# A routed expert layer whose turned tiles go through SBUF transfers instead of TensorE

## The chip, the cores and the metric

The kernel runs on one core of a Trainium2 chip. The metric is the device time of one execution in microseconds (us). Engines are named as in the profile: PE is TensorE (PEld its weight load), DVE is VectorE, ACT is ScalarE, POOL is GpSimd, SP is SyncE. Transfers issued from SP, POOL and ACT run in the queues q1, q0 and q10 of the same 16 DMA engines.

## The reference, cut to what matters

The input is 4 x 1024 rows of 1024 numbers, and a context of 4 x 1024 x 512. First comes a cross attention whose result is added to the input; then a mixture of eight experts, two for each row, and a shared expert. The change touches only the routed experts.

```python
x = x + _L0_xattn_ref(_layernorm(x), ctx_1024, Wq, bq, Wk, bk)
xt = _layernorm(x).reshape(4096, 1024)
scores = sigmoid(xt @ gate_w.T)
_, sel = top_k(scores + expert_bias, 2)
order = argsort(sel.reshape(-1), stable=True)
routed_in = xt[order // 2] * scores_sorted[:, None]
h = silu(ragged_dot(bf16(routed_in), w1t, group_sizes))      # 1024 -> 704
h = h * ragged_dot(bf16(routed_in), w3t, group_sizes)        # 1024 -> 704
routed_out = ragged_dot(h, w2t, group_sizes)                 # 704 -> 1024
shared = silu(xt @ sw1.T) * (xt @ sw3.T) @ sw2.T
out = x + shared.at[order // 2].add(routed_out)
```

## The kernel before, in words

The five engine programs are written out by hand, each a fixed list of instructions with waits on semaphores. Attention, the shared expert's first product and the routing come first; then the routed stage, 71 tiles (`ET`) of 128 rows, ordered by expert; then the shared expert's second product and the sum.

The rows that the routing has put in order lie in DRAM (`rows_d`). `load_g` (L502) brings a tile's 128 x 1024 bf16 rows into SBUF by a transposing transfer on SP's queue, into a ring of `GR` = 7 buffers, `GD` = 6 tiles ahead; it waits until the first product that read the buffer has ended. An expert's weights lie in one of three buffers (`EBUF`): an upper part (for the first product, 1024 x 1408) and a lower one (for the second, 768 x 1024, the last 64 rows zeros). POOL loads them: `load_up` (L643) in two transfers of 1408 KB, `load_down` (L650) in one of 1536 KB. From the fourth expert on, `load_up` waits until the last first product (`p_ru`) of the expert whose buffer it takes, and `load_down` until its last second product (`p_dn`). `loaded` tells TensorE by `g_w` when each part has landed. The load of the first expert follows the first `GD` input transfers.

A tile passes four steps:

- `routed_up` (L1579), the first product: 24 matmuls, the tile's rows as TensorE's loaded weights, into three PSUM banks that the next tile uses again. It waits until both halves of the product before have been read out (`v_rh`).
- `routed_silu` on ACT (L894) and `routed_product` on DVE (L1303), in two halves, give `rh`, 128 x 704 units in bf16, padded to 768 columns.
- `ht_turn` (L1603), the turn: six TensorE transposes of 128 x 128 into PSUM; `ht_out` (L1296) copies them on DVE into `ht`, one of two buffers.
- `routed_down` (L1591), the second product: 12 matmuls with `ht` as loaded weights. Halves of its result are taken out by ACT (`y_left`) and DVE (`y_right`), and stored from ACT's queue (`store_y`).

TensorE's order is: first product of tile t, second product of tile t - 1, turn of tile t (L1617 to L1624):

```python
routed_up(t, place, up_loaded)
if t >= 1:
    routed_down(t - 1, *before)
ht_turn(t)
```

SP's list for the stage (L544) is the input transfer of tile t + 6, and at t = 3 six raw transfers of the shared expert's second weights (`wd_raw`, 512 KB each). ACT and DVE split those into a high and a low part in tiles 10 to 15 (`wd_high`, `wd_low`), and DVE computes the rows of the results' gather (`slots`) from tile 20 on.

Of the kernel before, what the change touches and what calls it, by code (L numbers as in the profile page):

```python
# [16 lines left out]
P = 128  # L17
# [20 lines left out]
GROUP = 512  # L38
GR = 7
GD = 6  # L40
NG = TOK // GROUP
# [7 lines left out]
EBUF = 3  # L49
# [7 lines left out]
class Sems:  # L57


    def __init__(self, ctx, nc):  # L60
# [3 lines left out]
        def ring(name, n):  # L64
# [39 lines left out]
        self.p_ru, self.a_sil, self.v_rh = one("p_ru"), one("a_sil"), one("v_rh")  # L104
        self.p_ht, self.v_ht, self.p_dn, self.a_y, self.v_y, self.d_y = (
            one("p_ht"), one("v_ht"), one("p_dn"), one("a_y"), one("v_y"), ring("d_y", 2))
        self.c_pad, self.g_turn = one("c_pad"), one("g_turn")
# [8 lines left out]
class Mem:  # L116


    def __init__(self, nc, ctx):
# [132 lines left out]
        self.gt = [rt(f"gt{p}", [P, DC, P], BF16) for p in range(GR)]  # L252
        self.rh = [rt(f"rh{p}", [P, HC * P], BF16) for p in (0, 1)]
        self.ht = [rt(f"ht{p}", [P, HC, P], BF16) for p in (0, 1)]
        rl = region("rl", a1 + 57344, 7168)
# [23 lines left out]
def build(nc, x, xt, ctxt, wqk, bqk, gate_w, ebias, w13, w2, sw13, sw2, out):  # L279
# [10 lines left out]
    with ExitStack() as ctx:  # L290
# [81 lines left out]
        def sync_program(eng):  # L372
# [166 lines left out]
            def load_h0(t):  # L539
                if t >= 3:  # L540
                    eng.wait_ge(s.v_hl, 2 * (t - 2))
                eng.dma_start(m.h0[t % 3][:], h_d[0][:, :, t * P:(t + 1) * P]).then_inc(s.d_h0[t % 3], 16)

            for t in range(ET):  # L544
                if t + GD < ET:
                    load_g(t + GD)
                if t == 3:
                    for k in range(3):
                        eng.wait_ge(s.d_h[k], stored(NB * ITEMS - 3 + k))
                    for c in range(HC):  # L550
                        eng.dma_start(m.wd_raw[:, c], sw2[c]).then_inc(s.d_wd, 16)
                if t == 40:
                    eng.wait_ge(s.v_wd, HC + 1)
                    for n in range(3):
                        load_h0(n)
# [39 lines left out]
        def gpsimd_program(eng):  # L595
# [45 lines left out]


            def load_up(k, e):  # L643
                buf = (k + 2) % EBUF
                for cs in (slice(0, DC // 2), slice(DC // 2, DC)):
                    eng.dma_start(m.w_up[buf][:, cs, :],
                                  w13[bass.ds(e, 1)][:, :, cs, :].rearrange("o p c n -> p (o c) n")).then_inc(
                                      s.d_wup[buf], 16)

            def load_down(k, e):  # L650
                buf = (k + 2) % EBUF
                eng.dma_start(m.w_down[buf], w2[bass.ds(e, 1)].rearrange("o p c n -> p (o c) n")).then_inc(
                    s.d_wdn[buf], 16)

# [18 lines left out]

            def loaded(k):
                eng.wait_ge(s.d_wup[(k + 2) % EBUF], 32 * (k // EBUF + 1))
                eng.sem_inc(s.g_w, 1)  # L676
                eng.wait_ge(s.d_wdn[(k + 2) % EBUF], 16 * (k // EBUF + 1))
                eng.sem_inc(s.g_w, 1)

            for p in (0, 1):  # L680
                eng.memset(m.rh[p][:, HID:HC * P], 0.0).then_inc(s.c_pad, 1)
# [4 lines left out]
            for k in range(E):  # L686
                if k >= EBUF:
                    last = eng.value_load(m.ends[0:1, k - EBUF:k - EBUF + 1], min_val=1, max_val=ET)
                e = expert_of(k)
                if k >= EBUF:  # L690
                    eng.wait_ge(s.p_ru, last)
                    eng.sem_inc(s.g_turn, 1)
                elif k >= 1:
                    eng.wait_ge(s.p_ru, 2)
                load_up(k, e)
                if k >= EBUF:
                    eng.wait_ge(s.p_dn, last)
                    eng.sem_inc(s.g_turn, 1)
                load_down(k, e)
                loaded(k)  # L700

# [13 lines left out]
        def scalar_program(eng):  # L715
# [212 lines left out]
            for t in range(ET):  # L928
                routed_silu(t)
                if t >= 1:  # L930
                    y_left(t - 1)
                    store_y(t - 1)
                if 10 <= t < 10 + HC:
                    wd_high(t - 10)
                if 60 <= t < 63:
                    hidden_high(t - 60)
            y_left(ET - 1)
            store_y(ET - 1)

# [5 lines left out]
        def vector_program(eng):  # L945
# [349 lines left out]

            def ht_out(t):  # L1296
                eng.wait_ge(s.p_ht, t + 1)
                if t >= 2:
                    eng.wait_ge(s.p_dn, t - 1)
                eng.tensor_copy(m.ht[t % 2][:].rearrange("p c n -> p (c n)"),  # L1300
                                m.pd[:, 1].bitcast(BF16)[:, 0:HC * P]).then_inc(s.v_ht, 1)

            def routed_product(t):  # L1303
                if t >= 2:
                    eng.wait_ge(s.p_ht, t - 1)
                ups = (m.pc[:, 1, REST:2 * REST], m.pa[:, 0])
                for i, cols in enumerate(PARTS):
                    eng.wait_ge(s.a_sil, 2 * t + i + 1)
                    eng.tensor_tensor(m.rh[t % 2][:, cols], m.sil[:, cols], ups[i], ALU.mult).then_inc(s.v_rh, 1)  # L1309

# [25 lines left out]
            for t in range(ET):  # L1336
                if t >= 1:
                    ht_out(t - 1)
                routed_product(t)
                if t >= 1:  # L1340
                    y_right(t - 1)
                if 10 <= t < 10 + HC:
                    wd_low(t - 10)
                if 20 <= t < 20 + E + 2:
                    next(slot_steps)
                if 60 <= t < 63:
                    hidden_low(t - 60)
            ht_out(ET - 1)
            y_right(ET - 1)
# [21 lines left out]
        def tensor_program(eng):  # L1371
# [219 lines left out]
            def routed_down(t, place, down_loaded):  # L1591
                eng.wait_ge(s.g_w, down_loaded)
                eng.wait_ge(s.v_ht, t + 1)
                if t >= 1:
                    eng.wait_ge(s.a_y, t)
                    eng.wait_ge(s.v_y, t)
                for c in range(HC):
                    for i in (0, 1):
                        ins = eng.matmul(m.pb[:, i], m.ht[t % 2][:, c, :],  # L1599
                                         m.we[:, bass.ds(place + (DC * 2 * HID + c * D + i * 512), 512)], start=c == 0, stop=c == HC - 1)  # L1600
                ins.then_inc(s.p_dn, 1)

            def ht_turn(t):  # L1603
                eng.wait_ge(s.v_rh, 2 * (t + 1))
                if t >= 1:
                    eng.wait_ge(s.v_ht, t)
                else:
                    eng.wait_ge(s.c_pad, 2)
                to = m.pd[:, 1].bitcast(BF16)
                for c in range(HC):  # L1610
                    ins = eng.transpose(to[:, c * P:(c + 1) * P], m.rh[t % 2][:, c * P:(c + 1) * P], m.ident_b[:])  # L1611
                ins.then_inc(s.p_ht, 1)

            eng.wait_ge(s.v_plan, PLAN)
            eng.wait_ge(s.v_hs, NB * ITEMS - 1)
            eng.wait_ge(s.a_x2t, NT)
            for t in range(ET):  # L1617
                place, up_loaded, down_loaded = plan_of(t)
                routed_up(t, place, up_loaded)
                if t >= 1:  # L1620
                    routed_down(t - 1, *before)
                ht_turn(t)
                before = place, down_loaded
            routed_down(ET - 1, *before)  # L1624

# [74 lines left out]
```

## Time and profile before

| what | us |
|---|---|
| median of 3 runs (lowest to highest) | 1847.36 (1846.89 to 1847.47) |
| the profiled execution: its time | 1847.13 |
| its span, first to last instruction | 1845.5 |
| TensorE busy (98% of the span) | 1817.0 |
| VectorE busy (43%) | 787.7 |
| ScalarE busy (29%) | 539.7 |
| GpSimd busy (11%) | 199.4 |
| TensorE's granted clock, mean, as a share of full speed | 0.997 |
| DMA: moved, mean rate | 299.83 MB, 162 GB/s |

A busy share says how long an engine had an instruction, not whether the end waited for it. Matmuls are pipelined: an instruction's duration is longer than the distance to the next one, so blocks are measured from start to start. Times in the rows are from the span's start. A landing is the time from a transfer's issue to its semaphore.

### The profile page before, as it was taken

How to read it: one execution, taken by the hardware profiler on the slowest of the kernel's cores; microseconds unless marked ns; L12 is line 12 of the kernel's file. 1: busy time of each engine (PE TensorE's matmuls, PEld its weight loads, DVE VectorE, ACT ScalarE, POOL GpSimd, SP SyncE). 2: the span in 40 equal slices, each digit the busy share in tenths (PEclk: the TensorE clock that was granted, in tenths of full speed). 3: DMA queues.
4: the chain of work that ended last, by engine and by line, in shares of the span. 5: the costliest groups of instructions: out<-in, count | busy, mean ns of one | idle time of the engine just before them, and what ended most of it. 6: DMA issues, size and time to landing. Idle time of an engine off the chain costs nothing.

```text
span 1845.5 us, 25872 instructions
## 1 busy us (share of the span) xinstructions
PE 1817.0 (98%) x8823; PEld 1315.2 (71%) x8823; DVE 787.7 (43%) x1361; ACT 539.7 (29%) x742; POOL 199.4 (11%) x310
## 2 busy tenths in 40 slices
PE   8899999999999999999999999999999999999999
PEld 6678888888877778778778655555555555688887
DVE  5665666666633322223234123433222223365655
ACT  5644444444324323333242012211111122111110
POOL 0101111011101101110112000000000000122221
PEclk9999999999999999999999999999999999999999
DMA  7445644447634443343245896542567762487785
GB/s 241 163 156 186 194 156 158 156 149 230 211 117 165 139 139 103 113 148 114 99 137 181 168 252 144 122 111 69 123 140 164 166 148 64 152 268 257 243 269 182
DMA packets 198615, 299.83 MB, mean 162 GB/s; under 512 B 86112, under 2 KB 128224, under 8 KB 194528
## 3 DMA queue, kind: packets, MB, share of 16 engines
q1 hardware_dynamic: 173136, 205.10, 36.9%
q0 software_dynamic: 15136, 74.46, 15.6%
q10 hardware_dynamic: 10224, 18.62, 2.7%
q8 instruction: 82, 1.34, 0.3%
q14 instruction: 37, 0.30, 0.1%
HBM read 207.69 MB, written 107.48 MB: 171 GB/s over the span
## 4 chain that ended last, share of the span: by engine, by line
PE 93%; DMA 2%; issue 2%; DVE 2%; ACT 1%; SPq 1%; POOL 0%; POOLq 0%; ACTq 0%; DVEq 0%
PE ps_a L1515 12%; PE ps_c L1587 12%; PE ps_b L1515 10%; PE ps_b L1599 10%; PE ps_a L1441 9%; PE ps_b L1441 9%; PE ps_a L1587 7%; PE ps_a L1641 3%; PE ps_d L1641 3%; PE ps_b L1641 3%; PE ps_c L1641 3%; PE ps_d L1415 3%; PE ps_c L1409 2%; PE ps_d L1611 1%; PE ps_a L1383 1%
## 5 line engine op out<-in xcount | busy, mean ns | idle before, releaser
L1587 PE MATMUL ps_c<-we,rt_gt 128*128 x1136 | 309.2, 354 | 2.0 <-POOLq L676 1.4
L1515 PE MATMUL ps_a<-xt,wu 128*128 128x512 f32 x1152 | 266.1, 390 | 0.0
L1515 PEld LDWEIGHTS ps_a<-xt,wu 128*128 128x128 f32 x1152 | 215.6, 188 | 44.7
L1515 PE MATMUL ps_b<-xt,wu 128*128 128x512 f32 x960 | 223.8, 392 | 0.0
L1587 PE MATMUL ps_a<-we,rt_gt 128*128 x568 | 216.0, 380 | 0.0
L1515 PEld LDWEIGHTS ps_b<-xt,wu 128*128 128x128 f32 x960 | 180.6, 189 | 38.0
L1599 PE MATMUL ps_b<-we,rt_ht 128*128 x852 | 195.5, 379 | 1.5 <-DVE rt_ht L1300 1.1
L1587 PEld LDWEIGHTS ps_c<-we,rt_gt 128*128 128x128 bf16 x1136 | 111.1, 98 | 96.9 <-issue 5.0
L1599 PEld LDWEIGHTS ps_b<-we,rt_ht 128*128 128x128 bf16 x852 | 83.3, 98 | 98.3 <-issue 2.1
L900 ACT ACTIVATE rl_sil<-ps_c 128x192 f32<-128x192 f32 (+1 forms) x142 | 58.1, 461 | 311.9 <-PE ps_a L1587 311.9
L1309 DVE TENSOR_TENSOR rt_rh<-rl_sil,ps_c 128x192 bf16<-128x192 f32 x71 | 25.1, 354 | 283.3 <-ACT rl_sil L900 283.3
L1441 PE MATMUL ps_b<-att,rows_xh 128*128 128x512 f32 x512 | 141.0, 395 | 0.0
L1441 PE MATMUL ps_a<-att,rows_xh 128*128 128x512 f32 x512 | 140.9, 394 | 0.0
L1441 PEld LDWEIGHTS ps_a<-att,rows_xh 128*128 128x128 f32 x512 | 94.1, 188 | 18.2
L1441 PEld LDWEIGHTS ps_b<-att,rows_xh 128*128 128x128 f32 x512 | 94.1, 188 | 18.1
L1587 PEld LDWEIGHTS ps_a<-we,rt_gt 128*128 128x128 bf16 x568 | 55.6, 98 | 61.6 <-issue 0.9
L710 POOL DMA_INDIRECT late_yd<-y_d,keep_slot_all x64 | 62.7, 980 | 249.0 <-DVE late_xd L1356 137.1
L1356 DVE TENSOR_TENSOR late_xd<-late_xd,late_yd 128x1024 f32<-128x1024 f32 x64 | 78.1, 1221 | 12.7 <-DMA late_yd<-y_d,keep_slot_all 11.5
L1098 DVE TENSOR_TENSOR xt<-last_st,xt 128x512 fp32r<-128x512 f32 x56 | 38.0, 692 | 104.0 <-ACT xt L842 103.8
L1315 DVE CAST rl_y<-ps_b 128x512 bf16<-128x512 f32 x71 | 49.1, 691 | 77.3 <-PE ps_b L1599 76.0
L1441 PE MATMUL ps_b<-att,rows_xl 128*128 128x512 f32 x256 | 80.4, 390 | 0.0
L1441 PE MATMUL ps_a<-att,rows_xl 128*128 128x512 f32 x256 | 80.4, 390 | 0.0
(227 smaller groups left out, 2372.6 us busy)
## 6 DMA issues: line engine op xcount, KB each, us to landing
we<-in_w POOLq DMA_DIRECT2D x16, 1408.0 KB, 15.4
y_d<-rl_y ACTq DMA_DIRECT2D x71, 256.0 KB, 2.9
rows_xraw<-in_xt SPq DMA_DIRECT2D x32, 512.0 KB, 4.6
rows_xr<-in_x SPq DMA_DIRECT2D x32, 512.0 KB, 3.6
x_d<-rows_xr SPq DMA_DIRECT2D x32, 512.0 KB, 3.5
xt_d<-rows_x2t SPq DMA_DIRECT2D x32, 512.0 KB, 3.6
hid_xo<-x_d SPq DMA_DIRECT2D x32, 512.0 KB, 4.9
late_xd<-x_d SPq DMA_DIRECT2D x32, 512.0 KB, 5.0
```

Of the source, the lines that this page charges most:

```text
L710: eng.indirect_dma_start(m.yd[t % 3][:, k], None, y_d, bass.IndirectOffsetOnAxis(ap=m.slot_all[:, k, t:t + 1], axis=0)).then_inc(s.d_yd[t ...
L900: eng.activation(m.sil[:, cols], gates[i], ACT.Silu).then_inc(s.a_sil, 1)
L1098: eng.tensor_tensor(low, m.st2[n % 3][:], high.bitcast(F32), ALU.subtract).then_inc(s.v_s2, 1)
L1315: eng.tensor_copy(m.y[t % 2][:, 512:], m.pb[:, 1]).then_inc(s.v_y, 1)
L1356: eng.tensor_tensor(m.xd[t % 4][:], m.xd[t % 4][:], m.yd[t % 3][:, k], ALU.add).then_inc(s.v_s, 1)
L1409: ins = eng.matmul(energies(u)[:, h], q, kb[:, hl, h * 512:(h + 1) * 512], start=first, stop=last)
L1415: ins = eng.transpose(m.pd[:, c // 4, (c % 4) * P:(c % 4 + 1) * P], src[:, c * P:(c + 1) * P], m.ident_f[:])
L1441: ins = eng.matmul(o[:, h], x[t % 2][:, c, :], m.att[b % 2][:, hl, c, h * 512:(h + 1) * 512], start=first and c == 0, stop=last and c == D ...
L1515: ins = eng.matmul(bank[:, i], m.wu[k][:, hw, c, :], xb[:, hx, c, :], start=first and c == 0, stop=last and c == DC - 1)
L1587: ins = eng.matmul(to, m.gt[t % GR][:, c, :], m.we[:, bass.ds(place + (c * 2 * HID + first), cols)], start=c == 0, stop=c == DC - 1)
L1599: ins = eng.matmul(m.pb[:, i], m.ht[t % 2][:, c, :], m.we[:, bass.ds(place + (DC * 2 * HID + c * D + i * 512), 512)], start=c == 0, stop=c ...
L1641: ins = eng.matmul(to[:, i], h[:, c, :], w[:, c, i * 512:(i + 1) * 512], start=n == 0, stop=n == len(passes) - 1)
```

## The change

The turn is no longer TensorE's. `turn_h`, on SP, transposes `rh` into `ht` by a transfer from SBUF to SBUF when the product is ready; both have three buffers (`HR`). TensorE's order becomes first product of t, second product of t - 2, and the results' copies and stores follow two tiles behind. `ht_turn`, `ht_out` and their semaphores go; `routed_down` waits for the transfer (`d_ht`), and `routed_product` for the transfer that read its buffer three tiles before. The input ring has five buffers and is filled four tiles ahead. The lower weights come in two transfers of 768 KB; except for the first expert they are issued after the two upper ones have landed, so that no more than two are in flight. The six `wd_raw` transfers go out one at every second tile from 12 to 22; the splits move to tiles 30 to 35, the `slots` steps to 38 to 47.

```diff
--- before.py
+++ after.py
@@ -36,8 +36,9 @@
 DMA_RING = 8192
 KEEP = 7392
 GROUP = 512
-GR = 7
-GD = 6
+GR = 5
+GD = 4
+HR = 3
 NG = TOK // GROUP
 NU = 2 * NG
 BLK = 512
@@ -102,8 +103,8 @@
         self.d_wup, self.d_wdn, self.g_w = ring("d_wup", EBUF), ring("d_wdn", EBUF), one("g_w")
         self.d_g = ring("d_g", GR)
         self.p_ru, self.a_sil, self.v_rh = one("p_ru"), one("a_sil"), one("v_rh")
-        self.p_ht, self.v_ht, self.p_dn, self.a_y, self.v_y, self.d_y = (
-            one("p_ht"), one("v_ht"), one("p_dn"), one("a_y"), one("v_y"), ring("d_y", 2))
+        self.d_ht, self.p_dn, self.a_y, self.v_y, self.d_y = (
+            ring("d_ht", HR), one("p_dn"), one("a_y"), one("v_y"), ring("d_y", 2))
         self.c_pad, self.g_turn = one("c_pad"), one("g_turn")
 
         self.d_h0 = ring("d_h0_", 3)
@@ -250,8 +251,8 @@
         self.apart = apart // 2
         rt = region("rt", w + 24576, 20480)
         self.gt = [rt(f"gt{p}", [P, DC, P], BF16) for p in range(GR)]
-        self.rh = [rt(f"rh{p}", [P, HC * P], BF16) for p in (0, 1)]
-        self.ht = [rt(f"ht{p}", [P, HC, P], BF16) for p in (0, 1)]
+        self.rh = [rt(f"rh{p}", [P, HC * P], BF16) for p in range(HR)]
+        self.ht = [rt(f"ht{p}", [P, HC, P], BF16) for p in range(HR)]
         rl = region("rl", a1 + 57344, 7168)
         self.y = [rl(f"y{p}", [P, D], BF16) for p in (0, 1)]
         self.sil = rl("sil", [P, HID], F32)
@@ -541,14 +542,23 @@
                     eng.wait_ge(s.v_hl, 2 * (t - 2))
                 eng.dma_start(m.h0[t % 3][:], h_d[0][:, :, t * P:(t + 1) * P]).then_inc(s.d_h0[t % 3], 16)
 
+            def turn_h(t):
+                if t == 0:
+                    eng.wait_ge(s.c_pad, HR)
+                eng.wait_ge(s.v_rh, 2 * (t + 1))
+                if t >= HR:
+                    eng.wait_ge(s.p_dn, t - HR + 1)
+                eng.dma_start(m.ht[t % HR][:], m.rh[t % HR][:], transpose=True).then_inc(s.d_ht[t % HR], 16)
+
             for t in range(ET):
                 if t + GD < ET:
                     load_g(t + GD)
-                if t == 3:
+                turn_h(t)
+                if t == 12:
                     for k in range(3):
                         eng.wait_ge(s.d_h[k], stored(NB * ITEMS - 3 + k))
-                    for c in range(HC):
-                        eng.dma_start(m.wd_raw[:, c], sw2[c]).then_inc(s.d_wd, 16)
+                if 12 <= t < 12 + 2 * HC and t % 2 == 0:
+                    eng.dma_start(m.wd_raw[:, (t - 12) // 2], sw2[(t - 12) // 2]).then_inc(s.d_wd, 16)
                 if t == 40:
                     eng.wait_ge(s.v_wd, HC + 1)
                     for n in range(3):
@@ -640,6 +650,7 @@
             def load_up(k, e):
                 buf = (k + 2) % EBUF
                 for cs in (slice(0, DC // 2), slice(DC // 2, DC)):
@@ -649,8 +660,10 @@
 
             def load_down(k, e):
                 buf = (k + 2) % EBUF
-                eng.dma_start(m.w_down[buf], w2[bass.ds(e, 1)].rearrange("o p c n -> p (o c) n")).then_inc(
-                    s.d_wdn[buf], 16)
+                for cs in (slice(0, HC // 2), slice(HC // 2, HC)):
+                    eng.dma_start(m.w_down[buf][:, cs, :],
+                                  w2[bass.ds(e, 1)][:, :, cs, :].rearrange("o p c n -> p (o c) n")).then_inc(
+                                      s.d_wdn[buf], 16)
 
             def expert_of(k):
                 return eng.value_load(m.order[0:1, k:k + 1], min_val=0, max_val=E - 1)
@@ -671,13 +684,7 @@
                         m.dsp[t % 2 * TOPK + k][:], None).then_inc(s.d_dsp[t % 2 * TOPK + k], 16)
 
 
-            def loaded(k):
-                eng.wait_ge(s.d_wup[(k + 2) % EBUF], 32 * (k // EBUF + 1))
-                eng.sem_inc(s.g_w, 1)
-                eng.wait_ge(s.d_wdn[(k + 2) % EBUF], 16 * (k // EBUF + 1))
-                eng.sem_inc(s.g_w, 1)
-
-            for p in (0, 1):
+            for p in range(HR):
                 eng.memset(m.rh[p][:, HID:HC * P], 0.0).then_inc(s.c_pad, 1)
             for t in range(GD):
                 eng.wait_ge(s.d_g[t], 16)
@@ -693,11 +700,17 @@
                 elif k >= 1:
                     eng.wait_ge(s.p_ru, 2)
                 load_up(k, e)
+                if k == 0:
+                    load_down(k, e)
+                eng.wait_ge(s.d_wup[(k + 2) % EBUF], 32 * (k // EBUF + 1))
+                eng.sem_inc(s.g_w, 1)
                 if k >= EBUF:
                     eng.wait_ge(s.p_dn, last)
                     eng.sem_inc(s.g_turn, 1)
-                load_down(k, e)
-                loaded(k)
+                if k >= 1:
+                    load_down(k, e)
+                eng.wait_ge(s.d_wdn[(k + 2) % EBUF], 32 * (k // EBUF + 1))
+                eng.sem_inc(s.g_w, 1)
 
 
             eng.wait_ge(s.d_y[0], nth(ET - 1, 2))
@@ -927,15 +940,16 @@
 
             for t in range(ET):
                 routed_silu(t)
-                if t >= 1:
-                    y_left(t - 1)
-                    store_y(t - 1)
-                if 10 <= t < 10 + HC:
-                    wd_high(t - 10)
+                if t >= 2:
+                    y_left(t - 2)
+                    store_y(t - 2)
+                if 30 <= t < 30 + HC:
+                    wd_high(t - 30)
                 if 60 <= t < 63:
                     hidden_high(t - 60)
-            y_left(ET - 1)
-            store_y(ET - 1)
+            for t in (ET - 2, ET - 1):
+                y_left(t)
+                store_y(t)
 
 
             for t in range(3, NT):
@@ -1293,20 +1307,13 @@
                         plan()
 
 
-            def ht_out(t):
-                eng.wait_ge(s.p_ht, t + 1)
-                if t >= 2:
-                    eng.wait_ge(s.p_dn, t - 1)
-                eng.tensor_copy(m.ht[t % 2][:].rearrange("p c n -> p (c n)"),
-                                m.pd[:, 1].bitcast(BF16)[:, 0:HC * P]).then_inc(s.v_ht, 1)
-
             def routed_product(t):
-                if t >= 2:
-                    eng.wait_ge(s.p_ht, t - 1)
+                if t >= HR:
+                    eng.wait_ge(s.d_ht[t % HR], nth(t - HR, HR))
                 ups = (m.pc[:, 1, REST:2 * REST], m.pa[:, 0])
                 for i, cols in enumerate(PARTS):
                     eng.wait_ge(s.a_sil, 2 * t + i + 1)
-                    eng.tensor_tensor(m.rh[t % 2][:, cols], m.sil[:, cols], ups[i], ALU.mult).then_inc(s.v_rh, 1)
+                    eng.tensor_tensor(m.rh[t % HR][:, cols], m.sil[:, cols], ups[i], ALU.mult).then_inc(s.v_rh, 1)
 
             def y_right(t):
                 eng.wait_ge(s.p_dn, t + 1)
@@ -1334,18 +1341,16 @@
 
             slot_steps = slots()
             for t in range(ET):
-                if t >= 1:
-                    ht_out(t - 1)
                 routed_product(t)
-                if t >= 1:
-                    y_right(t - 1)
-                if 10 <= t < 10 + HC:
-                    wd_low(t - 10)
-                if 20 <= t < 20 + E + 2:
+                if t >= 2:
+                    y_right(t - 2)
+                if 30 <= t < 30 + HC:
+                    wd_low(t - 30)
+                if 38 <= t < 38 + E + 2:
                     next(slot_steps)
                 if 60 <= t < 63:
                     hidden_low(t - 60)
-            ht_out(ET - 1)
+            y_right(ET - 2)
             y_right(ET - 1)
 
 
@@ -1590,38 +1595,28 @@
 
             def routed_down(t, place, down_loaded):
                 eng.wait_ge(s.g_w, down_loaded)
-                eng.wait_ge(s.v_ht, t + 1)
+                eng.wait_ge(s.d_ht[t % HR], nth(t, HR))
                 if t >= 1:
                     eng.wait_ge(s.a_y, t)
                     eng.wait_ge(s.v_y, t)
                 for c in range(HC):
                     for i in (0, 1):
-                        ins = eng.matmul(m.pb[:, i], m.ht[t % 2][:, c, :],
+                        ins = eng.matmul(m.pb[:, i], m.ht[t % HR][:, c, :],
                                          m.we[:, bass.ds(place + (DC * 2 * HID + c * D + i * 512), 512)], start=c == 0, stop=c == HC - 1)
                 ins.then_inc(s.p_dn, 1)
-
-            def ht_turn(t):
-                eng.wait_ge(s.v_rh, 2 * (t + 1))
-                if t >= 1:
-                    eng.wait_ge(s.v_ht, t)
-                else:
-                    eng.wait_ge(s.c_pad, 2)
-                to = m.pd[:, 1].bitcast(BF16)
-                for c in range(HC):
-                    ins = eng.transpose(to[:, c * P:(c + 1) * P], m.rh[t % 2][:, c * P:(c + 1) * P], m.ident_b[:])
-                ins.then_inc(s.p_ht, 1)
 
             eng.wait_ge(s.v_plan, PLAN)
             eng.wait_ge(s.v_hs, NB * ITEMS - 1)
             eng.wait_ge(s.a_x2t, NT)
+            before = []
             for t in range(ET):
                 place, up_loaded, down_loaded = plan_of(t)
                 routed_up(t, place, up_loaded)
-                if t >= 1:
-                    routed_down(t - 1, *before)
-                ht_turn(t)
-                before = place, down_loaded
-            routed_down(ET - 1, *before)
+                if t >= 2:
+                    routed_down(t - 2, *before[0])
+                before = (before + [(place, down_loaded)])[-2:]
+            routed_down(ET - 2, *before[0])
+            routed_down(ET - 1, *before[1])
 
 
             def second(t):
```

## Rows read from the trace of the kernel before

**Rows 1.** Page, the chain that ended last, share of the span by engine.

```profile
...
PE 93%; DMA 2%; issue 2%; DVE 2%; ACT 1%; SPq 1%; POOL 0%; POOLq 0%; ACTq 0%; DVEq 0%
```

**Rows 2.** Timeline of tiles: start us, us, engine, line, tile, count, idle before.

```profile
...
1264.45 2.75 PE L1599 MATMUL ps_b<-we,rt_ht 128*128 x12
...
1265.50 0.69 DVE L1309 TENSOR_TENSOR rt_rh<-rl_sil,ps_a 128x512 bf16<-128x512 f32 x1
...
1267.04 0.50 PE L1611 MATMUL ps_d<-keep_ident_b,rt_rh 128*128 128x128 bf16 x6
...
1267.37 0.54 PE L1587 MATMUL ps_c<-we,rt_gt 128*128 x2
...
1272.12 2.75 PE L1599 MATMUL ps_b<-we,rt_ht 128*128 x12
```

**Rows 3.** Line L1611 alone, whole run: ns min/median/max, first and last start.

```profile
...
L1611 PE MATMUL ps_d<-keep_ident_b,rt_rh x426: 219/219/229, 1048.3 to 1590.3; 128*128 128x128 bf16 x142
```

**Rows 4.** Timeline, TensorE at the start of the routed stage.

```profile
...
1039.81 0.61 PE L1515 MATMUL ps_b<-xt,wu 128*128 128x512 f32 x2
1041.78 0.55 PE L1587 MATMUL ps_c<-we,rt_gt 128*128 x2 [1.35 <-POOLq L676]
...
1046.32 0.38 PE L1587 MATMUL ps_a<-we,rt_gt 128*128 x1
1048.33 0.51 PE L1611 MATMUL ps_d<-keep_ident_b,rt_rh 128*128 128x128 bf16 x6 [1.63 <-DVE rt_rh L1309]
1049.49 0.55 PE L1587 MATMUL ps_c<-we,rt_gt 128*128 x2 [0.65 <-issue]
```

**Rows 5.** Timeline, the end of the routed stage.

```profile
...
1588.53 0.69 DVE L1309 TENSOR_TENSOR rt_rh<-rl_sil,ps_a 128x512 bf16<-128x512 f32 x1
...
1591.63 2.76 PE L1599 MATMUL ps_b<-we,rt_ht 128*128 x12 [1.06 <-DVE rt_ht L1300]
```

**Rows 6.** One stretch: us, busy per engine, granted clock, DMA share, GB/s.

```profile
...
1050.20:1053.70 3.50, 3.50 (x11) 1.36 (x9) 0.00 (x0) 0.00 (x0) 0.00 (x0) 0.51 0.56 113
```

**Rows 7.** Line L506 from 1303 to 1304: one input transfer, undisturbed.

```profile
...
DMA to landing us min/median/max: 3.5/3.5/3.5
```

**Rows 8.** DMA queues, 1303.68 to 1307.5: packets, MB, share of 16 engines.

```profile
...
q1 hardware_dynamic: 1056, 0.26, 39.1%
```

**Rows 9.** Page, DMA issues: count, KB each, median us to landing.

```profile
...
we<-in_w POOLq DMA_DIRECT2D x16, 1408.0 KB, 15.4
```

**Rows 10.** Timeline of GpSimd's queue: weight loads of the second, third, fifth expert.

```profile
...
1056.73 1.09 POOL L646 DMA_DIRECT2D we<-in_w  x2 [31.37 <-PE ps_a L1587]
...
1084.53 1.09 POOL L646 DMA_DIRECT2D we<-in_w  x2 [26.13 <-issue]
...
1319.12 1.10 POOL L646 DMA_DIRECT2D we<-in_w  x2 [127.25 <-PE ps_a L1587]
1329.38 0.53 POOL L652 DMA_DIRECT2D we<-in_w  x1 [9.16 <-PE ps_b L1599]
```

**Rows 11.** Line L646, the two transfers issued at 1319.12 and 1319.65.

```profile
...
DMA to landing us min/median/max: 10.2/13.7/17.2
```

**Rows 12.** Line L652, the transfer issued at 1329.38.

```profile
...
DMA to landing us min/median/max: 16.3/16.3/16.3
```

**Rows 13.** Line L506, the input transfer issued beside them at 1319.4.

```profile
...
DMA to landing us min/median/max: 27.3/27.3/27.3
```

**Rows 14.** DMA queues while those weights are in flight, 1321 to 1336.

```profile
...
q0 software_dynamic: 271, 2.76, 88.2%
...
q1 hardware_dynamic: 232, 0.06, 2.8%
```

**Rows 15.** DMA queues when they are through, 1344 to 1347.

```profile
...
q1 hardware_dynamic: 1723, 0.43, 103.6%
```

**Rows 16.** Timeline of SyncE's queue: input transfers ahead of the stage, and blocked.

```profile
...
1008.68 10.96 SPq L506 DMA_TRANSPOSE rt_gt<-rows_d  x6
...
1085.45 31.68 SPq L506 DMA_TRANSPOSE rt_gt<-rows_d  x2
```

## The prediction, made before the changed kernel was run

> **What bounds the kernel now.** The chain of waits is read first: TensorE holds 93% of it [rows 1], so a change pays only where it takes time off TensorE or makes it wait. The timeline then gives the order inside the stage that the change touches, the 71 routed tiles. A tile is three blocks back to back: the second product of the tile before, from 1264.45; the turn, from 1267.04; the next tile's first product, from 1267.37 to 1272.12 [rows 2]. That is 2.59 + 0.33 + 4.75 = 7.67 us, with nothing between. The product of the two halves on VectorE ends at 1266.19, 1.74 us after the first product behind it, and 0.85 us ahead of the turn that waits for it. TensorE idles only at the stage's edges [rows 4, 5]. The span of the profiled execution is 1845.5 us, its time 1847.1, the median of the runs 1847.4; the sum is made against 1847.1.
>
> The second view is the DMA queues around a weight load, since the turn becomes a transfer. An undisturbed input transfer, itself a transposing one, lands 3.5 us after its issue [rows 7]. It is 1056 records on SyncE's queue, 32 of them not data by its 0.26 MB [rows 8], so 1024 of 256 bytes, 64 on each of 16 engines. The one issued at 1319.4, beside weights, lands after 27.3 us, at 1346.7 [rows 13]; the last weight transfer, of 1329.38, lands at 1345.7 [rows 10, 12]. While weights are in flight SyncE's queue passes 232 records and GpSimd's 271 [rows 14], one for one, although a weight record is some forty times larger: in 15 us 14.5 small records per engine. When the weights are through, 1723 pass in 3 us [rows 15]. So a transposing transfer beside weights lands about 1.0 us behind them.
>
> **The change, part by part.**
>
> *The turn leaves TensorE.* 426 matmuls are 71 turns of six [rows 3]. 69 lie in the dense flow: 69 x 0.33 = 22.8 us. With the turn gone the next first product starts where the turn did, and the product it needs is 0.85 us earlier, so that cover holds. VectorE loses its copy of the turned tile too; that is worth nothing, it isn't the bound.
>
> *The edges.* Four input transfers instead of six stand ahead of the first weight load: 2 x 10.96 / 6 = 3.7 us earlier [rows 16]. TensorE's earlier work ends at 1040.42 and the stage starts at 1041.78 [rows 4]: 1.3 us gained. The first product of tile 0 ends at 1046.53 (1041.78 + 4.75) and that of tile 1 starts at 1049.49, 2.96 us lost. Now tiles 1 and 2 both wait for a product with no second product between, 2 x 1.8 = 3.6: 0.6 us more. At the end the last second product starts at 1591.63, 1.56 us after the one before it ends (1589.22 - 1.74 + 2.59 = 1590.07) [rows 5]; with two second products still to run, the last transfer has 1589.22 + 3.5 = 1592.7 against 1592.66, so 1.5 gained. Sum of the gains: 22.8 + 1.3 - 0.6 + 1.5 = 25.0 us.
>
> *The new wait, in the steady flow.* A transfer for tile t is issued when the product is ready, 1.74 us after its first product. It is wanted two second and two first products after that same end, 2 x (2.59 + 4.75) = 14.68 us. The cover is 12.9 us: ample for 3.5 us, short beside weights. No row shows such a transfer from SBUF; by size it is 768 records, 48 per engine, and I price it as the input transfer. Lower bound 3.5 us, upper bound 27.3 us [rows 7, 13].
>
> Take the load of 1319.12. Six tiles of 7.67 after 1272.12, the first product that releases it ends at 1318.2; the weights leave 0.9 us later and the turned tile's transfer at 1319.9, behind them. By one record for one, 16 weight records per engine (2816 KB in 11,264-byte pieces, the size by the program's slices) let about 16 of its 48 pass. The two upper transfers land at 1319.65 + 17.2 = 1336.85 [rows 11], the turned tile 1.0 us later, 1337.85. It is wanted at 1318.2 + 14.7 = 1332.9. TensorE waits 5.0 us, with all its later work queued behind.
>
> The lower halves now wait for the upper ones to land and for the second product that stands still, so there is a pause of some us in which SyncE's queue drains (at 1723 in 3 us, two turned and one input transfer need about 4.5 us). The lower halves then take 1345.7 - 1336.85 = 8.8 us, less than the cover of 12.9: 0 to 1 us more, counted as 0. Eight loads (16 upper transfers [rows 9]) less the first three leave five: 5 x 5.0 = 25.0 us.
>
> *TensorE's clock.* After idling 1.63 and 0.65 us the granted clock falls to 0.51, the lower of its two levels, for 3.5 us [rows 4, 6], which loses 1.7 us. A wait of 5 us should do the same: 5 x 1.7 = 8.5, bounds 0 and 8.5.
>
> *The start.* The second and third expert's weights follow each other with short pauses. Tile 1's first product ends about 1053.5 (1040.5 + 4.75 + 1.8 + 4.75, and 1.7 at the lower clock); the load leaves 0.9 later, its upper part lands at 1054.4 + 0.5 + 17.2 = 1072.1, the turn of tile 1 at 1073.1. TensorE wants it at 1067.4: 5.7 us. The lower part lands near 1083.3 (8.8 and an estimated 2.4 of pause), tile 2's turn by 1084.3, wanted at 1080.5: 3.8 us. The third expert's upper part lands near 1102 and the turn caught there at 1103; if that is tile 3's it is wanted at 1091.7, 11.2 us; if tile 3 slips through the pause and tile 4's is caught, at 1099.0, 3.9 us. Together 13.4 to 20.7; I take 17. Bounds: 5.7, if only the first is late, and 31, if one more is caught at 11.
>
> *Edits that cost nothing.* The first product's input, four tiles ahead instead of six, has 4 x 7.67 = 30.7 us against 27.3 beside weights, and TensorE's waits lengthen that. Transfers on SyncE's queue behind a blocked issue (31.68 us for two [rows 16]) are the input and, at every second of twelve tiles, a raw shared weight, wanted much later; the splits moved to tile 30 and the slot steps moved to 38 lie on idle VectorE and ScalarE. If the four tiles didn't cover, the first product would wait instead, at the same price as the turn. Stores two tiles behind have two buffers as now.
>
> **The sum.** -25.0 + 25.0 + 8.5 + 17 = +25.5; 1847.1 + 25.5 = 1872.6, say 1872 us. Own range: five waits without the clock and only one wait at the start, +5.7, to 31 at the start and a few us from lower halves, +45: 1853 to 1892.
>
> The Trainium skill, "DMA: Bandwidth & Descriptors", section "Queues, rings and completion order", says that each engine takes turns between its queues by packets, and that a packet is typically 9 to 17 descriptors. If a turn were such a packet against one weight record, 48 records would pass in 3 to 6 turns and rival B would hold. The rows count one record for one.
>
> **Rivals.** *B, the turned tiles get through beside weights* (more than one record a turn, or larger records from SBUF): no wait above, 1847.1 - 25.0 = 1822. For it: no row shows SBUF as source. Against it: 232 to 271 [rows 14], and the input transfer's 27.3. *This one ends on the faster side; it decides if 48 records need under about 13 us beside weights.* *C, each load holds the turn until its lower halves have landed as well,* since the issue on SyncE is blocked and the pause is missed: the wait is that of the input transfer, 27.3 less some 13, 14 us at each of five loads, 70, with the clock 8.5 and 31 at the start: 1847 - 25 + 109 = 1931. For it: the 31.68 us block [rows 16]. Against it: the lower halves wait for the very second product that wants the turn. *D, the gain doesn't come:* the product is late by more than 0.85 us and TensorE idles where the turn was, so up to 23 us return on top of the forecast: 1895. Against it: VectorE and ScalarE lose work.
>
> **How the numbers follow.** Forecast 74%, B 13%, C 9%, D 4%. The runs tell about 0.2%, 3.7 us, from no change. Faster is B with the forecast's lowest corner, 0.14; same 0.04; slower 0.82. The range, 1842 to 1902, holds the forecast with D and leaves out B and C, 0.2 in all.
>
> **What would show it.** No matmuls at the turn and tiles of 7.35 us between loads; after each release of an upper load, one idle of about 5 us on TensorE ahead of a second product, released by the new transfer, then some 3.5 us at the lower clock; two to four such idles before 1110. A new transfer beside weights with a landing of about 18 us. The forecast is wrong if those land in under 13 us, if idles come after the lower halves too, or if the first product waits for its input.

## The result

The changed kernel takes 1882.6 us at the median of three executions against 1847.4, a ratio of 1.0184 (95% interval 1.0164 to 1.0204): 35 us slower, as forecast in sign, 10 us more than forecast. The profiled execution, one of the three, took 1878.5 us, its span 1876.9. One further execution took 4932 us, which nothing here explains; it is left out of the median and the ratio.

The chain of the page of the changed kernel, shares of the span by engine, answers to [rows 1]. TensorE's share falls, and transfers come in:

```profile
...
PE 82%; DMA 8%; another core or an unknown queue 5%; issue 2%; DVE 1%; ACT 1%; POOLq 0%; POOL 0%; SPq 0%; ACTq 0%; DVEq 0%
```

The timeline of TensorE in the changed kernel: two tiles between loads, and every second product ahead of which it idled 0.8 us or more (columns as in [rows 2], the idle time and its releaser at the end; `issue` or `POOLq` there does not name the transfer that was waited for, which the landings below do):

```profile
...
1070.10 4.42 PE L1604 MATMUL ps_b<-we,rt_ht 128*128 x12 [5.83 <-issue]
...
1101.01 4.33 PE L1604 MATMUL ps_b<-we,rt_ht 128*128 x12 [7.04 <-POOLq L706]
...
1204.51 5.30 PE L1604 MATMUL ps_b<-we,rt_ht 128*128 x12 [6.30 <-issue]
...
1258.63 2.75 PE L1604 MATMUL ps_b<-we,rt_ht 128*128 x12
1261.22 0.54 PE L1592 MATMUL ps_c<-we,rt_gt 128*128 x2
...
1265.98 2.75 PE L1604 MATMUL ps_b<-we,rt_ht 128*128 x12
...
1345.08 5.16 PE L1604 MATMUL ps_b<-we,rt_ht 128*128 x12 [5.51 <-issue]
...
1413.20 5.24 PE L1604 MATMUL ps_b<-we,rt_ht 128*128 x12 [6.80 <-issue]
...
1479.99 4.28 PE L1604 MATMUL ps_b<-we,rt_ht 128*128 x11 [5.40 <-issue]
...
1539.78 3.16 PE L1604 MATMUL ps_b<-we,rt_ht 128*128 x7 [6.70 <-issue]
...
1619.28 2.76 PE L1604 MATMUL ps_b<-we,rt_ht 128*128 x12 [0.98 <-DVE rl_y L1322]
...
1623.02 2.76 PE L1604 MATMUL ps_b<-we,rt_ht 128*128 x12 [0.98 <-DVE rl_y L1322]
```

A tile between loads is 1265.98 - 1258.63 = 7.35 us, where it was 7.67 [rows 2]: the turn is gone. The price stands in brackets: five waits at the late loads (6.30 + 5.51 + 6.80 + 5.40 + 6.70 = 30.7 us), two at the start (12.9 us), two at the end (2.0 us). In two rows, 1479.99 and 1539.78, the trace lacks records of the block of twelve; both blocks start 0.2 us after their turned tile has landed, as the others do. The second products after a wait that are there as a whole last 4.3 to 5.3 us in place of 2.75. That is the clock; these stretches of the changed kernel (columns as in [rows 6]) show TensorE from 1204.5 on at the lower level, and back at the higher one before 1212:

```profile
...
1204.50:1208.40 3.90, 3.89 (x10) 1.49 (x11) 0.00 (x0) 0.00 (x0) 0.00 (x0) 0.50 1.00 251
1208.40:1212.00 3.60, 3.55 (x15) 1.53 (x15) 0.69 (x1) 0.58 (x1) 1.06 (x2) 0.77 0.88 137
```

How one wait comes about is read off three places. GpSimd's queue in the changed kernel, around the load behind the wait at 1204.51:

```profile
...
1184.25 1.10 POOL L657 DMA_DIRECT2D we<-in_w  x2 [82.23 <-PE ps_a L1592]
1210.52 1.10 POOL L664 DMA_DIRECT2D we<-in_w  x2 [25.17 <-PE ps_b L1604]
```

SyncE's line of the turned tiles, the one transfer issued at 1185.1, behind the upper weights (undisturbed ones of this line land in 2.7 to 2.8 us):

```profile
...
L551 SPq DMA_TRANSPOSE rt_ht<-rt_rh x1: 1434/1434/1434, 1185.1 to 1185.1; - x1
...
DMA to landing us min/median/max: 19.2/19.2/19.2
```

The upper transfers issued at 1184.25 and 1184.8:

```profile
...
DMA to landing us min/median/max: 10.9/14.7/18.6
```

And the DMA queues of that load from 1187 to 1200 (packets, MB, share of 16 engines), the answer to [rows 14]:

```profile
...
q0 software_dynamic: 238, 2.50, 92.2%
q10 hardware_dynamic: 167, 0.31, 6.2%
q1 hardware_dynamic: 197, 0.05, 2.8%
```

The turned tile lands at 1185.13 + 19.2 = 1204.3, 0.9 us behind the second upper transfer (1184.78 + 18.6 = 1203.4), and TensorE goes on at 1204.5. SyncE's small records and the weights' large ones pass about one for one again. The lower half leaves only at 1210.5, after the second product that waited.

### The profile page after: what moved, and what is told of

Read it like the earlier page. It is cut to its first block, busy times and chain, and to the rows that moved or that the text cites. A ratio compares the mean times of both kernels' runs of the same rounds, so it can differ in the third digit from the quotient of the medians.

```text
span 1876.9 us, 24921 instructions
## 1 busy us (share of the span) xinstructions
PE 1801.2 (96%) x8346; PEld 1288.8 (69%) x8397; DVE 753.8 (40%) x1290; ACT 539.7 (29%) x742; POOL 205.3 (11%) x319
## 4 chain that ended last, share of the span: by engine, by line
PE 82%; DMA 8%; another core or an unknown queue 5%; issue 2%; DVE 1%; ACT 1%; POOLq 0%; POOL 0%; SPq 0%; ACTq 0%; DVEq 0%
PE ps_a L1520 14%; PE ps_b L1520 12%; PE ps_a L1446 9%; PE ps_b L1446 9%; DMA we<-in_w 8%; PE ps_b L1604 7%; PE ps_c L1592 7%; PE ps_a L1592 3%; PE ps_a L1636 3%; PE ps_d L1636 3%; PE ps_b L1636 3%; PE ps_c L1636 3%; PE ps_d L1420 3%; PE ps_c L1414 2%
## 5 line engine op out<-in xcount | busy, mean ns | idle before, releaser
L1604 PE MATMUL ps_b<-we,rt_ht 128*128 x842 | 209.3, 399 | 46.8 <-issue 36.7
L1592 PE MATMUL ps_a<-we,rt_gt 128*128 x538 | 203.9, 379 | 0.0
L919 ACT CAST rl_y<-ps_b 128x512 bf16<-128x512 f32 x71 | 41.5, 585 | 187.8 <-PE ps_b L1604 187.8
```

Source lines behind the costliest of these rows:

```text
L919: eng.copy(m.y[t % 2][:, 0:512], m.pb[:, 0]).then_inc(s.a_y, 1)
L1592: ins = eng.matmul(to, m.gt[t % GR][:, c, :], m.we[:, bass.ds(place + (c * 2 * HID + first), cols)], start=c == 0, stop=c == DC - 1)
L1604: ins = eng.matmul(m.pb[:, i], m.ht[t % HR][:, c, :], m.we[:, bass.ds(place + (DC * 2 * HID + c * D + i * 512), 512)], start=c == 0, stop= ...
```

## The experiments

All are compared with the kernel before on the same chip; its median there was 1845.5 us in the first four and 1845.1 in the others, so ratios are what counts. In the diffs `-` is the changed kernel unless the text says otherwise.

**Late loads left out.**

```diff
-                load_up(k, e)
+                if k < EBUF:
+                    load_up(k, e)
...
-                if k >= 1:
+                if 1 <= k < EBUF:
                     load_down(k, e)
...
```

The kernel leaves out the weights of the fourth to the eighth expert, and the waits for them.

> The changed kernel without the weight loads of the fourth to the eighth expert (their tiles use what lies in the three buffers). Theory T: TensorE's five waits after tile 17 come from those loads alone; they sum to 30.7 us in the changed kernel's trace, and the lower clock after them costs about 2 us each. The time falls by some 41 us, to 1837 to 1843; the transfers of turned tiles after 1180 all land in about 2.8 us. Rival S, the wait belongs to SyncE's queue itself (two transposing transfers for each tile): the waits stay and the time is within 5 us of 1880.

Measured: 1838.0 us, ratio 0.9955 (0.9938 to 0.9971), 0.0229 below the changed kernel, 42 us. All 63 transfers of turned tiles issued after 1130 in this run land in at most 4.5 us:

```profile
...
L551 SPq DMA_TRANSPOSE rt_ht<-rt_rh x63: 1211/1217/1262, 1133.3 to 1588.6; - x63
...
DMA to landing us min/median/max: 2.7/2.7/4.5
```

So the waits come from the weights beside the transfers, and SyncE's queue alone carries both transposing streams with room to spare. Of the 42 us, 30.7 are the waits; the other 11 or so are left for the lower clock, about 2.3 us for each. The trace of the changed kernel agrees: from the end of each of the five waits on, the granted clock costs 2.8, 2.4, 2.5, 1.6 and 2.4 us (time multiplied by what the clock lacks of full speed), 11.6 in all.

**The same bytes in smaller records.**

```diff
-                for cs in (slice(0, DC // 2), slice(DC // 2, DC)):
+                for cs in (slice(c, c + 1) for c in range(DC)):
                     eng.dma_start(m.w_up[buf][:, cs, :], ...
```

> The upper weights in eight transfers of 352 KB instead of two of 1408 KB, issued at once: the same bytes, but records of 2816 bytes instead of 11264. Theory T, one record for one: 64 weight records on an engine let the 48 of a turned tile pass after three quarters of the load, so its transfer lands in about 14 to 15 us instead of 18 to 20, against the 12.9 that are covered; the five waits shrink from 6 us to 1 to 2, the time to 1840 to 1855. Rival R, a transposing transfer is held until the weights ahead of it are through, whatever their records: the landing stays at 18 us or more, the time within 5 us of 1880.

Measured: 1884.3 us, ratio 1.0200 (1.0175 to 1.0226), no better than the change. By the time alone that is the rival's number; the trace says otherwise. The queues of this run from 1193 to 1205, beside the load of 1187, and the landing of the turned tile issued at 1188.2:

```profile
...
q0 software_dynamic: 726, 1.80, 82.5%
q1 hardware_dynamic: 815, 0.20, 14.4%
```

```profile
...
DMA to landing us min/median/max: 16.7/16.7/16.7
```

Weight records a quarter as large pass in larger number, and the small ones keep step: 726 and 815 in 12 us, where the change passed 238 and 197 in 13. The turned tile landed earlier, 16.7 us instead of 19.2, at 1204.9, while the last of the eight pieces landed only at about 1212; it was not held until the load was through. One for one holds. My expectation of the time missed twice over. At the five late loads the landing was 16.7 to 17.8 us instead of 14 to 15, so the waits there shrank only to between 3.8 and 4.9 us, 21.9 in all, and not to 1 to 2. And the load left GpSimd over 4.5 us and took 25 us where the change's two upper transfers took 19, and the tiles after it were caught as well: besides the two at the end this run has 13 waits at second products where the change has seven. The longest of them, 11.6 us, stands behind a stretch of slow transfers (last section), not behind the longer load alone.

**One weight transfer in flight.**

```diff
-                for cs in (slice(0, DC // 2), slice(DC // 2, DC)):
+                for i in range(4):
+                    cs = slice(i * DC // 4, (i + 1) * DC // 4)
                     eng.dma_start(m.w_up[buf][:, cs, :], ...).then_inc(s.d_wup[buf], 16)
+                    if k >= 1:
+                        eng.wait_ge(s.d_wup[buf], 64 * (k // EBUF) + 16 * (i + 1))
...
```

The two lower transfers likewise wait for each other.

> Each load after the first expert's in six transfers (four upper of 704 KB, two lower of 768 KB), each issued after the one before has landed. Theory T: the pause after each, some 3 us, lets 1700 small records pass, more than the 768 of a turned tile, so its transfer lands in under 11 us, inside the 12.9 that are covered; no wait at the five loads, little at the start: 1847 less the 25 us of gains, plus 2 for the two waits on result copies at the end, 1822 to 1830. Rival R, a turned tile is held until the whole load is through: loads last some 45 us instead of 36, waits of over 20 us each, over 1900.

Measured: 1821.0 us, ratio 0.9859 (0.9842 to 0.9877): faster than both kernels. One wait at a load is left in the profiled execution, which took 1827.6 us:

```profile
...
1203.07 4.45 PE L1610 MATMUL ps_b<-we,rt_ht 128*128 x12 [3.62 <-issue]
```

The turned tile behind it, issued at 1186.4, landed after 16.5 us, not under 11, beside the fourth expert's third piece, issued at 1186.6, which landed after 15.4 us. The expectation of the run with two pairs of banks, below, puts this down to the raw shared weights on SyncE's queue. The trace doesn't bear it out. The raw transfers nearest to it on SyncE's queue:

```profile
...
1180.28 0.58 SPq L561 DMA_DIRECT2D wd_raw<-in_sw  x1
...
1200.26 0.79 SPq L561 DMA_DIRECT2D wd_raw<-in_sw  x1
```

The first landed after 8.6 us, at 1188.9, and the next left at 1200.3. Between them, from 1190 to 1198, the DMA engines moved 53 GB/s (columns as in [rows 6]):

```profile
...
1190.00:1198.00 8.00, 8.00 (x41) 3.86 (x40) 1.73 (x3) 1.40 (x3) 0.00 (x0) 1.00 0.68 53
```

That is a stretch of slow transfers like those of the last section. The rival, that a turned tile is held until the whole load is through, falls.

**The turn back on TensorE, all other edits kept.** Here `-` is the kernel before.

```diff
-GR = 7
-GD = 6
+GR = 5
+GD = 4
...
-                if t == 3:
+                if t == 12:
...
-                load_down(k, e)
-                loaded(k)
+                eng.wait_ge(s.d_wup[(k + 2) % EBUF], 32 * (k // EBUF + 1))
...
```

> The kernel before (turn on TensorE, second product one tile behind) with all other edits of the change: four weight transfers with two in flight, input ring of five, four ahead, raw weights spread, splits and slot steps later. Theory T: these edits cost nothing beside the turn and give 1.3 us at the stage's start: 1845 to 1847. Rival: the four tiles ahead or the spread loads are what costs, then 1850 or more, with TensorE waiting ahead of a first product.

Measured: 1844.4 us, ratio 0.9995 (0.9985 to 1.0004). The ring of five, the loads in four and the later splits are worth nothing measurable either way without the transfer; the loss comes with the turned tiles' transfers.

**The second product three tiles behind.**

```diff
-GR = 5
-GD = 4
-HR = 3
+GR = 4
+GD = 3
+HR = 4
...
-                if t >= 2:
-                    routed_down(t - 2, *before[0])
+                if t >= 3:
+                    routed_down(t - 3, *before[0])
```

> The changed kernel with the second product three tiles behind (four buffers for the product and for the turned tile, input ring of four, three ahead); loads as in the change. Theory T: the cover grows by a tile, from 12.9 to 20.2 us, and the landings beside the upper weights are 18.2 to 19.7 us, so the five waits go; one more wait for a product at the start (1.8 us) and one more for a result copy at the end (1.0): 1825 to 1838. Rival: the input transfers, now three tiles or 22 us ahead, are the ones that come late, and TensorE waits ahead of a first product instead: 1850 or more.

Measured: 1849.2 us, ratio 1.0016 (0.9993 to 1.0039). Both theories were half right. TensorE's longer idles at loads in this run:

```profile
...
1104.07 0.92 PE L1593 MATMUL ps_c<-we,rt_gt 128*128 x2 [7.54 <-issue]
...
1219.77 0.55 PE L1593 MATMUL ps_c<-we,rt_gt 128*128 x2 [2.70 <-issue]
...
1364.88 4.75 PE L1605 MATMUL ps_b<-we,rt_ht 128*128 x12 [8.00 <-POOLq L713]
...
1431.30 0.92 PE L1593 MATMUL ps_c<-we,rt_gt 128*128 x2 [10.27 <-POOLq L713]
```

Only one stands ahead of a second product (L1605) now; three stand ahead of a first product (L1593), whose input transfer came late, being only three tiles ahead. The turned tile that TensorE waits for at 1364.88 and the inputs of 1219.77 and 1431.30 were caught beside the lower halves of a load, no longer beside the upper ones. The room that covers one transfer was taken from the other; the loss is cut from 34 us to 3, and the gain doesn't come. The profiled execution took 1861 us, 12 more than the median, and the longest of these waits follows a stretch of slow transfers (last section), so the sizes of its waits are not those of the median.

**Loads as before.** `load_up`, `load_down` and `loaded` of the kernel before, with the turn by transfer:

```diff
-                if k >= 1:
-                    load_down(k, e)
+                load_down(k, e)
+                loaded(k)
```

> The changed kernel with the weight loads of the kernel before (two upper and one lower transfer, the lower not held until the upper have landed). Theory T: at the five late loads nothing changes, since the lower part there waits for the second product that the turn holds up; at the start, where it does not, the turned tiles wait for the whole load, 8 us more at each of two: 1885 to 1905. Rival: holding the lower part back made loads longer and was itself the cost, then 1870 or less.

Measured: 1886.2 us, ratio 1.0212 (1.0195 to 1.0229), its interval overlaps that of the change. The five late waits are 5.3 to 6.4 us, as in the change. The two at the start grow, from 5.8 and 7.0:

```profile
...
1075.98 4.09 PE L1602 MATMUL ps_b<-we,rt_ht 128*128 x12 [12.36 <-POOLq L689]
...
1103.54 5.30 PE L1602 MATMUL ps_b<-we,rt_ht 128*128 x12 [11.36 <-POOLq L689]
```

That is 10.9 us more of waiting, where 16 were expected; the ratio is higher only by 0.0028, some 5 us, and the intervals overlap. In the traces, holding the lower half back shortens the waits where nothing else holds it, at the first loads, and nowhere else; in the time this is not clear of the noise.

**One in flight, two pairs of banks, raw weights moved.** On top of the run with one transfer in flight:

```diff
-                        ins = eng.matmul(m.pb[:, i], m.ht[t % HR][:, c, :],
+                        ins = eng.matmul((m.pb, m.pd)[t % 2][:, i], m.ht[t % HR][:, c, :],
...
-                if t == 12:
+                if t == 26:
```

> The changed kernel with one weight transfer in flight (1821 us by itself), second products in two pairs of PSUM banks by turns, and the raw shared weights at tiles 26 to 36 instead of 12 to 22 (splits at 38, first hidden loads at 46, slot steps at 46). Theory T: the one wait left in the run with one transfer in flight, 3.6 us at 1203, stands where a weight piece took 15.5 us beside raw shared weights, so it goes with the lower clock behind it (2 us), and the two waits of 1 us for result copies at the end go: 1811 to 1817. Rival: the wait belongs to the fourth expert's load whatever lies beside it, then 1818 to 1822.

Measured: 1816.5 us, ratio 0.9839 (0.9822 to 0.9855), the fastest: 1.6% below the kernel before. The turned tiles' transfers of the whole run:

```profile
...
L551 SPq DMA_TRANSPOSE rt_ht<-rt_rh x71: 1211/1218/3225, 1044.0 to 1556.9; - x71
...
DMA to landing us min/median/max: 2.7/4.8/10.8
```

The slowest, 10.8 us, stays inside the cover of 12.9, and no idle of 0.7 us or more is left in the stage but the two for a product at its start. The two waits for result copies at the end are gone. The banks and the moved raw weights went in together, so their shares of the 4 us below the run with one transfer in flight are not told apart, and the intervals of the two runs overlap. That moving the raw weights took away the wait at 1203 is not shown: that wait followed a stretch of slow transfers, and this profiled execution has none.

**And three tiles behind.** The same with `HR` = 4, ring of four and three ahead.

> As the run with one transfer in flight and two pairs of banks, with the second product three tiles behind. Theory T: with one transfer in flight the cover of 12.9 us is enough, so the extra tile gives nothing and costs one more wait for a product at the start: 0 to 3 us above that run. Rival: turned tiles still come late now and then, and this run is the faster of the two by 2 us or more.

Measured: 1818.5 us, ratio 0.9847 (0.9830 to 0.9863): 2 us above the run before by the medians, within their intervals. With one transfer in flight the extra tile gives nothing.

## Why the prediction held, and where it missed

The forecast was 25.5 us slower, the medians say 35.2. The turned tiles' transfers were late beside the upper weights by the mechanism foretold, and none of the three signs of a wrong forecast came; several terms of the sum were mis-sized, and one, at the end, had the wrong sign.

*The turn's worth.* 69 tiles of 7.35 instead of 7.67 us are 22 us, against 22.8 [rows 2]. The product was never late; rival D didn't come.

*The five late waits.* The mechanism held in each part: the turned tile's transfer leaves behind the upper weights, passes one for one, lands 0.9 us behind the second upper transfer (1.0 forecast), and the lower half waits for the stuck second product and catches nothing (it takes 11 to 14 us, not 8.8, and the turned tiles beside it land within 10.3, inside the cover). Its size was 30.7, not 25.0: the load that I took as the sample [rows 11] had its second upper transfer in after 17.2 us; in the changed kernel the five took 17.6 to 19.1, 18.4 on average. The sample was the quickest of the five of the kernel before, whose mean is 17.6; a term multiplied by five deserved that mean, which would have given 2 of the missing 5.7 us. The rest is that the loads took longer in the changed kernel, which I had not allowed for.

*The clock.* Priced at 1.7 us a wait from the one low stretch of 3.5 us [rows 6], bounds 0 to 8.5 in all. Run and trace leave 11.6 for the five, above the upper bound: after four of them the lower level lasted 6.8 us instead of 3.5, part of it inside the wait. The stretch of 1204.50 to 1212.00 shows one case, which loses 3.9 x 0.50 + 3.6 x 0.23 = 2.8 us. I took the length of a low stretch as fixed from a single case. Nor did the lower level follow each short wait: I had counted 1.7 us of it ahead of tile 1's end, but after the two waits of 1.86 us for a product the granted clock stayed at 1.00.

*The start.* 17 forecast, two waits of 12.9 measured. Tile 1's wait came as worked out (5.8 against 5.7), some 3 us earlier than forecast. Tile 2's (3.8) didn't: its transfer, issued at 1066.0, landed after 5.5 us in the pause behind the upper weights; I had it wait for the lower half, after a pause of 2.4 us that no row shows; the lower half left 0.6 us after the upper part had landed. Then tile 4 was caught, the second of the two cases named, for 7.0 us instead of 3.9. That the start came out 4 us cheaper and took back part of the other misses is luck.

*The end.* Forecast 1.5 gained, measured 0.7 lost: between the end of the last first product and that of the last second product, three second products need 1625.43 - 1615.55 = 9.9 us by the starts of the blocks, 2.1 over three times 2.59; before it was 1.4 over [rows 5]. The step that failed is the gain of 1.5 at the end, and with it the sentence that stores two tiles behind have two buffers as now. Two buffers for the results they have, but one pair of PSUM banks, and second products that follow each other directly must wait for the copy out, 0.98 us each.

Put together by their measured sizes, -22.1 - 1.3 + 0.8 + 0.7 + 30.7 + 11.6 + 12.9 = +33.3 us (the first product's start and the two product waits at 1.3 and 0.8). The lower clock after the two waits at the start, 3.3 us in the trace less the 1.7 that the kernel before lost there [rows 6], makes it +34.9. The medians say 35.2, but the waits are read from one execution: from the end of TensorE's earlier work to the end of the last second product the two traces differ by 33.2 us, so the sum holds to within some 2 us. Forecast was +25.5: the misses at the late waits (6), the clock at them (3) and the end (2) add up, the waits at the start take 4 off.

*Rivals.* B falls on the rows: 197 small to 238 large records, and 815 to 726 when both are small. By the rule of the Trainium skill ("DMA: Bandwidth & Descriptors", "Queues, rings and completion order") taken with 9 to 17 descriptors of the small transfer to a turn, an estimate is that 48 would have passed in 3 to 6 turns; the counts agree with its turn-taking, but at one record to a turn. C, the hold until the lower half is through, was seen only at the start with the loads as before.

## What to carry to other kernels

Before work is moved from the bounding engine to a transfer, read off the trace what that queue's transfers take beside the largest load in the same stretch, and set that, not the undisturbed landing, against the cover that the schedule gives. Here the small-record transfer passed beside large-record ones by counts, not bytes, and the remedy was a pause: bulk transfers one at a time, each after the last has landed, turned this loss of 1.8% into a gain of 1.4%. And when two blocks that had something between them come to follow each other, look at every buffer they share, PSUM included.

## What the hardware showed that was not expected

The lower clock around a wait of 5 to 7 us lasted 6.8 us in six of the changed kernel's seven cases and 3.4 in one, where 3.5 had been seen before [rows 6]. And in some executions transfers crawl for 5 to 11 us: in the run with the second product three tiles behind, the stretch ahead of the wait at 1431.30 (columns as in [rows 6]) has DMA engines marked busy, and 50 GB/s moved:

```profile
...
1420.00:1431.20 11.20, 1.03 (x5) 0.29 (x3) 0.71 (x2) 0.58 (x1) 0.00 (x0) 0.66 1.08 50
```

The run without late loads has one such stretch, from 1090 to 1095, at 62 GB/s, ahead of a wait of 19.5 us in its profiled execution; the run with one transfer in flight has the one shown there; the run with small records has several, among them from 1218 to 1226 at 25 GB/s and from 1550 to 1560 at 44 GB/s. These four profiled executions took 7 to 12 us more than the medians of their kernels. Transposing transfers and weights were in flight together each time, but so they were in the other traces, in which no such stretch stands beside a load. What sets it off was not tried and stays open.
